# A decoder kernel: the MLP and the gate of the delta rule put into one unrolled stage

### What does this kernel compute?

```python
def _L0_ffn_ref(hidden_states, gate_w, up_w, down_w, expert_weight, ln_gamma, ln_beta):
    logits = jnp.einsum('bsh,he->bse', hidden_states, gate_w)        # 8 experts
    routing_weights, _ = jax.lax.top_k(logits, 2)
    h = jnp.square(jax.nn.relu(jnp.einsum('bsh,hi->bsi', hidden_states, up_w)))   # 1024 wide
    shared_out = jnp.einsum('bsi,ih->bsh', h, down_w)
    moe_out = jnp.einsum('bsh,hd->bsd', hidden_states, expert_weight) * routing_weights.sum(-1, keepdims=True)
    y = shared_out + moe_out
    return (y - mean(y)) * rsqrt(var(y) + EPS) * ln_gamma + ln_beta

x = _layernorm(x + _L0_ffn_ref(x, ...))
# _L1_attn_ref(x, ...), the gated delta rule, begins with
beta = jax.nn.sigmoid(x @ w_b)                                       # 32 heads
g = -jnp.exp(a_log) * jax.nn.softplus(x @ w_a + dt_bias)
g = jnp.cumsum(g in chunks of 64)
qkv = x @ w_qkv
```

### Which lines change?

`stage_mlp` is gone, and the first block of `stage_delta` does both parts, with no loop: one list of events, which every engine walks in the same order. The unit after next enters behind the exit of a unit; the products of `up` of unit s+1 stand between the `down` products of unit s and its exit. Each weight has a semaphore of its own. The norms go tile by tile, and the scale by gamma is folded into the first one. Each half of a normed unit is transposed from its SBUF tile and multiplied by `wab`; GpSimd writes the second copy `xT`. The softplus and the sums go unit by unit. The rows are still stored to DRAM, where only the last norm of the delta rule reads them.

```diff
+                yield from enter(0) + wide(0)
+                for s in range(UNITS):
+                    if s + 1 < UNITS:
+                        yield from enter(s + 1)          # turn x2, mix x4
+                    if s:
+                        yield "decay", s - 1, 0
+                    yield from narrow(s)                 # down x4
+                    if s:
+                        yield "sum", s - 1, 0
+                    if s + 1 < UNITS:
+                        yield from wide(s + 1)           # up x8
+                    yield from leave(s)                  # flip, ab, flip, ab, soft
+                yield "decay", UNITS - 1, 0
+                yield "sum", UNITS - 1, 0
...
                 def _(pe):
-                    pe.wait_ge(weights_in, START + 16 * 6)
-                        pe.wait_ge(x_in, START + turn * 16 + 16)
+                        elif what == "flip":
+                            pe.wait_ge(ln[1].out, START + s * TS + i * HALF + HALF)
+                            pe.wait_ge(yT_ready, START + max(s * 2 + i - 1, 0))
+                            for c in range(DC):
+                                for t in range(HALF):
+                                    last = pe.transpose(pt[i][...], y[u][:, i * HALF + t, c * P:c * P + P], ident[:, :])
+                        elif what == "ab":
+                            pe.wait_ge(yT_ready, START + s * 2 + i + 1)
+                            ... matmul(pab, yT[i], wab)
+                        elif what == "sum":
+                            pe.wait_ge(g_ready, START + s + 1)
+                            ... matmul(b, g[u], upto), matmul(pg, upto, g[u])
                 def _(act):
+                        elif what == "up":
+                            act.wait_ge(filled, full(event))
+                            act.wait_ge(h_ready, START + max(s * IC + i - 1, 0))
+                            act.activation(rl[i % 2][:, :], b[:, :], ACT.Relu).then_inc(rl_ready, 1)
+                        elif what == "flip":
+                            act.wait_ge(y_filled, START + s * 2 + i + 1)
+                            ... copy(yT[i], pt[i])
+                        elif what == "soft":
+                            act.wait_ge(ab_ready, START + s + 1)
+                            act.activation(eb[u][:, :, :], ab[u][:, :, 0:NV], ACT.Exp, scale=-1.0).then_inc(eb_ready, 1)
+                            act.wait_ge(abs_ready, START + s + 1)
+                            act.activation(ey[u][:, :, :], yabs[u][:, :, :], ACT.Exp, scale=-1.0).then_inc(ey_ready, 1)
+                            act.wait_ge(ey_ready, START + s + 1)
+                            act.activation(ly[u][:, :, :], ey[u][:, :, :], ACT.Ln, bias=ones[:, 0:1]).then_inc(ly_ready, 1)
                 def _(dve):
+                    dve.wait_ge(gamma_in, START + 16)
+                        elif what == "down":
+                            dve.tensor_tensor(r0[i][:, :], b[:, 0:D], moe[u][:, i, :], ALU.add).then_inc(ln[0].r, 1)
+                            norm_stats(dve, ln[0], ..., turn, 1)
+                            dve.scalar_tensor_tensor(out=centred[i], in0=r0[i], scalar=mv[0][i][:, 0:1], in1=gamma, op0=ALU.subtract, op1=ALU.mult)
+                            dve.wait_ge(ln[0].rstd, START + turn + 1)
+                            dve.scalar_tensor_tensor(out=r1[i], in0=centred[i], scalar=rstd[0][i], in1=xb[u][:, i, :], op0=ALU.mult, op1=ALU.add)
+                            norm_stats(dve, ln[1], ..., turn, 1)
+                            norm_apply(dve, ln[1], [y[u][:, i, :]], ..., turn, 1)
                 def _(pool):
+                        elif what == "up":
+                            pool.wait_ge(rl_ready, START + s * IC + i + 1)
+                            pool.tensor_tensor(h[:, i, :], rl[i % 2][:, :], rl[i % 2][:, :], ALU.mult).then_inc(h_ready, 1)
+                        elif what == "down":
+                            for j in PAIR:
+                                norm_rstd(pool, ln[j], [mv[j][i]], [var[j][i]], eps, power, [rstd[j][i]], s * TS + i, 1)
+                        elif what == "flip":
+                            ... tensor_copy(xT[:, c, ...], yT[i][:, c, :])
...
-    stage_mlp(nc, x[2], x[3], A)
-    stage_delta(nc, x[3], x[4], scan, xbuf, ytok, A)
+    stage_delta(nc, x[2], x[3], x[4], scan, xbuf, ytok, A)
```

More of the change, by code:

```diff
@@ L1736, in stage_delta @@
         with ExitStack() as ctx:
[L1737 to L1744 removed]
+            m = Mem(nc, ctx, "mlp")
@@ new lines, in stage_delta @@
+            I, E, RING = 1024, 8, 4
+            IC, PAIR, HALF = I // P, range(2), TS // 2
+            wm, wup, wdown = m.sb("wm", [P, DC, D + E]), m.sb("wup", [P, DC, I]), m.sb("wdown", [P, IC, D])
+            gamma, offset = m.sb("gamma", [P, D]), m.sb("offset", [P, D])
+            wab, upto = m.sb("wab", [P, DC, 2 * NV]), m.sb("upto", [P, P])
+            dt, alog, rate = (m.sb(n, [P, NV]) for n in ("dt", "alog", "rate"))
+            x = [m.sb(f"x{s}", [P, TS, D]) for s in range(UNITS)]
@@ new lines, in stage_delta @@
+            xb, moe, y = ([m.sb(f"{n}{u}", [P, TS, D]) for u in PAIR] for n in ("xb", "moe", "y"))
+            turned = [m.sb(f"turned{u}", [P, DC, N]) for u in PAIR]
+            gates, top = ([m.sb(f"{n}{u}", [P, TS, E]) for u in PAIR] for n in ("gates", "top"))
+            scale = [m.sb(f"scale{u}", [P, TS]) for u in PAIR]
+            rl, h = [m.sb(f"rl{j}", [P, N]) for j in PAIR], m.sb("h", [P, IC, N])
+            r0, r1, centred = ([m.sb(f"{n}{t}", [P, D]) for t in range(TS)] for n in ("r0", "r1", "centred"))
@@ new lines, in stage_delta @@
+            st, mv = ([[m.sb(f"{n}{j}{t}", [P, k]) for t in range(TS)] for j in PAIR] for n, k in (("st", 6), ("mv", 2)))
+            var, rstd, waiter = ([[m.sb(f"{n}{j}{t}", [P, 1]) for t in range(TS)] for j in PAIR] for n in ("var", "rstd", "waiter"))
+            yT = [m.sb(f"yT{j}", [P, DC, HALF * P]) for j in PAIR]
+            ab = [m.sb(f"ab{u}", [P, TS, 2 * NV]) for u in PAIR]
+            eb, eb1, ya, yn, yabs, ey, ly, yp, sp_, g = ([m.sb(f"{n}{u}", [P, TS, NV]) for u in PAIR] for n in
@@ L1752, in stage_delta @@
-            step, eb_ready, rate_ready, ey_ready, ly_ready = (m.sem(n) for n in ("step", "eb_ready", "rate_ready", "ey_ready", "ly_ready"))
-            g_ready, gsum_filled, gT_filled, gT_ready = (m.sem(n) for n in ("g_ready", "gsum_filled", "gT_filled", "gT_ready"))
-            ab_done = m.sem("ab_done")
+            bank = [m.ps(f"bank{k}") for k in range(RING)]
+            pt, pab, pg = [m.ps(f"pt{j}") for j in PAIR], m.ps("pab"), m.ps("pg")
+            x_in = m.sems("x_in", UNITS)
+            mixed_in, up_in, down_in, gamma_in, offset_in, gate_in = (m.sem(n) for n in ("mixed_in", "up_in", "down_in", "gamma_in", "offset_in", "gate_in"))
@@ new lines, in stage_delta @@
+            scan_out, stored = m.sem("scan_out"), m.sems("stored", 2)
+            filled, turned_ready, gates_ready, top_ready, scale_ready, moe_ready = (
+                m.sem(n) for n in ("filled", "turned_ready", "gates_ready", "top_ready", "scale_ready", "moe_ready"))
+            rl_ready, h_ready, xb_ready, centred_ready = (m.sem(n) for n in ("rl_ready", "h_ready", "xb_ready", "centred_ready"))
+            ln = [NormSems(m, j) for j in PAIR]
+            y_filled, yT_ready, xT_ready, ab_filled, ab_ready = (
+                m.sem(n) for n in ("y_filled", "yT_ready", "xT_ready", "ab_filled", "ab_ready"))
@@ new lines, in stage_delta, with order, enter, wide @@
+            step, abs_ready, ly_ready, ey_ready, rate_ready = (m.sem(n) for n in ("step", "abs_ready", "ly_ready", "ey_ready", "rate_ready"))
+            eb_ready, g_ready, gsum_filled, gsum_ready, gT_ready = (
+                m.sem(n) for n in ("eb_ready", "g_ready", "gsum_filled", "gsum_ready", "gT_ready"))
+            def order():
+                def enter(s):
+                    return [("turn", s, c) for c in range(DC)] + [("mix", s, t) for t in range(TS)]
+                def wide(s):
+                    return [("up", s, i) for i in range(IC)]
+                def narrow(s):
+                    return [("down", s, t) for t in range(TS)]
+                def leave(s):
+                    return [(what, s, j) for j in PAIR for what in ("flip", "ab")] + [("soft", s, 0)]
+                yield from enter(0) + wide(0)
[12 more added lines that the diff above has]
+                yield "sum", UNITS - 1, 0
@@ new lines, in stage_delta, with place, emptied @@
+            READER = {"turn": (turned_ready, DC), "mix": (moe_ready, TS), "up": (rl_ready, IC), "down": (ln[0].r, TS), "sum": (gT_ready, 1)}
+            fills = [event for event in order() if event[0] in READER]
+            number = {event: k for k, event in enumerate(fills)}
+            def place(event):
+                return bank[number[event] % RING]
+            def emptied(event):
+                k = number[event] - RING
+                if k < 0:
+                    return filled, START
```

(116 more changed lines are left out.)

369 lines of the change are left out of this document (104 added, 265 removed).

### What does the profiler show before the change?

The page is one execution under the profiler, slowest core; times in us unless marked ns, Lnnn a source line. Parts: engine busy times, 40 slices in busy tenths (PEclk is TensorE's granted clock), DMA queues, the critical chain, the costliest instruction groups (busy, mean ns, idle before and its releaser), DMA issues. The chain is left out here.

```text
span 3889.9 us, 101183 instructions
## 1 busy us (share of the span) xinstructions
PE 3301.8 (85%) x37346; PEld 2253.1 (58%) x37346; DVE 2436.1 (63%) x4488; ACT 1911.5 (49%) x5105; POOL 1954.1 (50%) x2800
## 2 busy tenths in 40 slices
PE   8998699675499999999999999999998188869990
PEld 6776466453266666666666666666666145446650
DVE  5554466232377777777777777777776368634446
ACT  1111255310266666666666666666665167635550
POOL 2232433231166665665655656555664337657772
PEclk9999799886699999999999999999999589989995
DMA  2000554100121111111112111111210367456655
GB/s 77 11 16 5 136 122 99 51 17 29 42 58 47 44 48 44 53 46 46 47 39 56 47 47 47 39 50 44 56 36 19 96 143 190 125 189 213 209 159 201
DMA packets 240609, 295.69 MB, mean 76 GB/s; under 512 B 59669, under 2 KB 204633, under 8 KB 233465
## 3 DMA queue, kind: packets, MB, share of 16 engines
q1 hardware_dynamic: 221720, 254.42, 23.5%
q0 software_dynamic: 18432, 34.96, 2.6%
HBM read 172.74 MB, written 132.12 MB: 78 GB/s over the span
## 5 line engine op out<-in xcount | busy, mean ns | idle before, releaser
L2128 PE MATMUL head_ring<-gd_xT,head_w 128*128 128x512 f32 x1024 | 518.2, 630 | 21.8 <-POOL head_eye L2561 19.9
L2536 POOL TENSOR_TENSOR head_V<-head_V,gd_ones 128x512 bf16<-128x512 f32 x128 | 133.0, 1040 | 474.5 <-DVE head_V L2409 474.5
L1615 POOL DMA_INDIRECT ytok<-exp_y,exp_cur x256 | 251.6, 983 | 124.8 <-issue 72.4
L2384 DVE SCALAR_TENSOR_TENSOR head_cb_V<-head_ring,head_taps,head_cb_V 128x504 f32<-128x504 f32 (+2 forms) x384 | 279.9, 729 | 12.2 <-ACT head_cb_V L2273 7.5
L2128 PEld LDWEIGHTS head_ring<-gd_xT,head_w 128*128 128x128 f32 x1024 | 179.8, 196 | 158.3 <-issue 129.0
L2247 PE MATMUL head_by<-head_wo,head_ogT 128*128 128x256 f32 x1024 | 258.4, 396 | 9.5 <-issue 6.0
L2137 PE MATMUL head_ring<-head_w,gd_xT 128*128 128x256 f32 x1024 | 258.2, 395 | 2.2 <-DVE head_cb_V L2384 2.2
L2415 DVE TENSOR_TENSOR head_Xs<-head_bx,head_join 128x512 bf16<-128x512 f32 x320 | 220.0, 688 | 61.9 <-PE head_bx L2169 55.9
L1059 DVE TENSOR_REDUCE cf_top<-cf_near 128x4 f32<-128x1024 f32 x128 | 155.3, 1219 | 89.6 <-PE cf_near L907 87.9
L2247 PEld LDWEIGHTS head_by<-head_wo,head_ogT 128*128 128x128 f32 x1024 | 187.0, 192 | 40.2 <-issue 14.6
L2310 ACT CAST head_Tt<-head_btt 128x512 bf16<-128x512 f32 x320 | 191.1, 597 | 36.8 <-PE head_btt L2177 35.8
(11 more groups left out here) (350 smaller groups left out, 9090.3 us busy)
## 6 DMA issues: line engine op xcount, KB each, us to landing
xbuf<-head_blank SPq DMA_DIRECT2D x64, 552.0 KB, 4.3
exp_xg<-xbuf SPq DMA_DIRECT2D x64, 552.0 KB, 5.2
head_gi<-scan SPq DMA_DIRECT2D x64, 256.0 KB, 5.4
ytok<-head_blank SPq DMA_DIRECT2D x64, 256.0 KB, 4.4
sum_yg<-ytok SPq DMA_DIRECT2D x16, 1024.0 KB, 7.0
moe_w<-moe_w SPq DMA_DIRECT2D x32, 384.0 KB, 3.2
cb_Q<-qd SPq DMA_DIRECT2D x48, 192.0 KB
cb_K<-kd SPq DMA_DIRECT2D x48, 192.0 KB
```

Source lines behind the costliest of these rows:

```text
L1615: pool.indirect_dma_start(ytok, bass.IndirectOffsetOnAxis(ap=cur[i % AHEAD][s][:, b:b + 1], axis=0), y[i % RESULTS][s][:, b, :], None, bou ...
L2128: last = pe.matmul(b[:, :], w[:, c, FEAT[what]], xT[:, c, n % UNITS * N:n % UNITS * N + N], start=c == 0, stop=c == DC - 1)
L2384: dve.scalar_tensor_tensor(out=out, in0=by_seq(bank_of(f, n))[:, :, 0:SEQ - s], scalar=taps[:, TAP[f], KS - 1 - s:KS - s], in1=out, op0=AL ...
```

### How long did it take before?

| What | Value |
|---|---|
| median of three runs | 3891.45 us |
| the profiled execution: time, span | 3891.68 us, 3889.9 us |
| granted clock of TensorE, mean | 0.927 |
| busy share of the span: PE, DVE, ACT, POOL | 85%, 63%, 49%, 50% |
| first transfer of the MLP stage, of the gate stage, of the head loop | 735.21, 934.95, 1013.56 us |

### Did it help?

The edit saved 1.8% of the run time.

With the change the kernel takes 3823.91 us (median of 4 runs, 3819.26 to 3826.32) against 3891.16 us before (4 runs): ratio 0.9824, interval 0.9807 to 0.9841, or 67 us less. The forecast was 3835 us, 3816 to 3859. The profiled execution took 3819.26 us, its span is 3817.5 us, its mean granted clock 0.936.

What follows compares the result with a forecast made beforehand. The 278 us stretch was held by TensorE in the MLP and latency in the gate; start 11, work 130 and 17, stalls 30 and 5, tail 22, boundary 12 sum to 227, 51 less, called 56: 3835 us, range 3816 to 3859.

Steps and rivals of the forecast that it cites:

- The bound of the stretch: First MLP transfer to head loop, 278 us: nothing else overlaps it, MLP bound by TensorE, gate by latency; losses come off the end.
- What TensorE has to do: MLP and gate products: 136 us become about 130 at full clock, the gate's 33 us about 17.
- 7 us gained: Start of the MLP: only transposes and mix move ahead, since the banks hold up back until gamma has come; 7 us gained.
- The stalls of the rounds: Exits and next entries: TensorE alternates with ScalarE and waits behind softplus; 10 us for each of three rounds, 5 us low clock.
- The tail: End of the stretch: the last unit's last norms, exit, softplus and sums are exposed, about 22 us.
- The boundary of 12 us: Between the last unit and the start of the head loop: 12 us.
- The sum of the terms, 227: First MLP transfer to head loop: 11 (start) + 130 + 17 + 30 + 5 + 22 + 12 is 227 us against 278.
- The 5 us taken off at the end: Whole stretch: some stalls fall under other work, so the gain was put at 56 us rather than 51.
- The way to the other side: In-order exits block TensorE, half clock for most of the stage: 147 us become about 290, kernel 3910 us; slower overall 0.03.
- The table loads: Softplus chain at the exits: two table loads of 1.28 us each if Exp and Ln evict each other.

### Why was the prediction right in direction and size, and where its terms were off?

The cause of the gain, outright: the kernel fell from 3891.16 to 3823.91 us (ratio 0.9824, interval 0.9807 to 0.9841), and the stretch from the MLP's first transfer to the head loop from 278.4 to 210.9 us. Of these 67.5 us the new order of the MLP alone brings 36.4: with the unrolled MLP and the old gate stage behind it that stretch took 242.0 us and the kernel 3859.96 us. (By that kernel's time the share is 30 us, 23 to 36 by the interval; the code behind the stretch, the same in all kernels, varies by 13 us.) The remaining 31.1 us come from the gate, which no longer reads its rows back through one buffer in a stage of its own. Of these, 16.0 us are the serial reloads: with four buffers and four loads at once behind the unrolled MLP the stretch took 226.0 us, and the old gate stage 62.6 in place of 78.8. The other 15.1 us no run splits; in the trace of the unrolled MLP with the old gate stage 12.1 us pass between the issue of the last store (893.76) and the first gate transpose (905.82), a boundary and a first reload that the changed kernel does not have. That the gate's products stand between those of the MLP brings nothing: with all exits (the gate's work on a unit) moved behind the MLP the stretch took 207.3 us and the kernel 3821.44 us.

**The bound of the stretch held.** The prediction said that nothing else overlaps the stretch, so that what it loses comes off the end. It lost 67.5 us, and the time 67; that the two agree so closely is in part luck, as the code behind the stretch varies by more than their difference.

**What TensorE has to do was sized right.** 130 us at full clock for the MLP and 17 for the gate were forecast. With the exits last, the MLP's products took 129.7 us at a clock of 1.00, 124.6 of them busy, with 5 us more (at full clock) of transposes and mix products (those with the expert weight and the router) ahead. A unit's gate work is 3.3 us and its sums 1.3, 18.4 for four units. The 17 had been halved from 33 us, read in a stretch that reaches into the head loop; the gate's own products before, at low clock, are 29.7 us.

**The MLP's own gain was in the sum, but not named.** The prediction got its total by putting TensorE's work at full clock and a list of stalls in place of the measured 182 us up to the last down product; it never said what had made them so long. The trace of before has it: TensorE waits 17.7 us for h (the squared relu, made by GpSimd) and 10.0 us for the moe copies (the mix products, scaled by ScalarE), the long ones followed by products at low clock. GpSimd, in order, stands in the norms of one unit while the squares of the other are due, and VectorE works at four tiles of norms while the mix chain of the next turn is due:

```profile
802.95 0.61 POOL L83 TENSOR_TENSOR mlp_var<-mlp_mv,mlp_eps 128x1 f32<-128x1 f32 x4 [4.67 <-DVE mlp_mv L76]
...
805.64 6.07 POOL L1394 TENSOR_TENSOR mlp_h<-mlp_rl 128x512 f32<-128x512 f32 x6
...
806.77 0.60 ACT L1337 ACTIVATE mlp_rl<-mlp_bank 128x512 f32<-128x512 f32 x1 [9.04 <-POOL mlp_h L1394]
...
838.62 3.90 DVE L92 TENSOR_SCALAR mlp_y<-mlp_r,mlp_mv,mlp_rstd 128x256 f32<-128x256 f32 x4 [0.99 <-POOL mlp_rstd L86]
...
842.44 0.15 DVE L1348 COPY mlp_gates<-mlp_bank 128x8 f32<-128x8 f32 x1
```

GpSimd waits 4.7 us for VectorE inside the norms, and six squares follow behind their roots; ScalarE's relu waits 9.0 us for them. VectorE reads the router's product, made by 833.5, only at 842.44, behind the last of the four norms. With the MLP unrolled these waits are 2.4 and 4.3 us in place of 17.7 and 10.0, and from the last down product to the next stage it is 14.1 us in place of 18.2: 25.1 of the 36.4 us; low clock behind the waits is among the rest. Put back one at a time into the unrolled MLP, of 163.2 us, norms four tiles at a time cost 10.4 us (1.2 of them ahead of any norm) and two turns of two units 13.6 us. The two give at most 24.0 of the 36.4 us. The other 12.4 us are not shown by a run of their own. Some 2.9 of them are the earlier start of the products; that the two make each other worse is argued from the waits of the two-turn kernel, 2.2 and 4.3 us in place of 7.9 and 10.0 with both; what folding gamma into the first norm brings (VectorE's four products by gamma took 4.9 us) was not measured by itself. No kernel with both undone was run.

**"7 us gained" at the start was too much.** The prediction counted transposes and mix products moved ahead as time won. With TensorE waiting for all weights again the first `up` run (the MLP's wide products) began 5.9 us later and ended 2.9 us later, and the stretch took 211.7 us, 0.8 more; the medians, 3828.24 and 3823.91 us, are 4.3 apart, with runs that overlap. `up` waits for gamma's transfer anyway, through VectorE and the banks, and in the changed kernel TensorE, idle for 3.4 us before it, began it at half clock: 16.91 us for a run that takes 13.90 at full clock.

**The stalls of the rounds were sized too large: 30 us and 5 of low clock, against 19.** A round is what stands between a unit's exit and the down products of the next. From the last `up` product to the next unit's first down product it is 16.1, 17.4 and 4.7 us; the work in it at full clock is 8.2, 8.2 and 3.3 us. So 7.9, 9.2 and 1.4 us are lost, low clock included. The first two are near the 10 forecast; the third round has no entry behind its exit, so its softplus holds nobody up. The prediction counted three entries behind exits where the order has two. That the softplus makes the wait was right: behind the transposes and mix products of the entering unit instead of ahead of them, it made the stretch 4.7 us shorter. Of the 9.8 us of waits 6.6 went, but 3.5 us came back as a wait for banks which VectorE had not read and 1.3 at the last norms.

**The tail and the boundary.** 22 us were forecast for the last unit, beyond 4 us of its gate products: 26. From the last down product to the store of scan it is 19.8 us. The boundary of 12 us was 12.3. The sum of the terms, 227, was 16 us above the 210.9 measured: 16 too much in the rounds, 6 in the tail, and small terms of the other sign, 7 together (the start 12.4 in place of 11, the gate's work 1.4, the first `up` run at half clock 3, the last down run 1.7; less than 1 is a wait in the second unit's entry). The 5 us taken off at the end, since "some stalls will fall under other work", were right in sign. What is left between the 56 us forecast and the 67.5 lost is the same error of the rounds and the tail.

**The way to the other side did not come.** It was TensorE at half clock for most of the stage. The mean granted clock from 752 to 842 and from 842 to 914 is 0.91 and 0.93. Around the first exit it does fall (0.70 from 802 to 819): the gate products of its second half take 1.94 us where those of its first half take 1.08, the level of 1.2 in place of 2.4 GHz. The price named for this rival, 3910 us, does not follow either: its 143 us on top of the sum of 227 make a stretch of 370 us, 92 longer than before. The Trainium skill, "TensorE: Matmul & The Clock Gate", section "What's actually happening", says that the gate knows these two levels only and that idleness brings the lower; the traces agree, with 128x512 instructions 0.85 or 0.43 us apart.

**The table loads came as feared.** The prediction allowed two of 1.28 us for each unit if Exp and Ln evict each other. The lines of the changed kernel show four loads at Ln and three at Exp, against one at Ln in the gate stage before:

```profile
L1726 ACT ACT_TABLE_LOAD x4 | 5.1, 1283 | 0.1
...
L1722 ACT ACT_TABLE_LOAD x3 | 3.8, 1283 | 0.1
```

In each exit but the first, the Exp load has ended when the rows for the Exp come from VectorE, so only the load at Ln lies in the softplus's chain. The Trainium skill, "ScalarE: Activation LUTs", section "What ACT_TABLE_LOAD costs", gives 1283 ns for a load and another 1380 ns for a drain. The trace agrees with the 1283 and not with the drain: the last Exp ends at 928.91, the load runs from 928.93 for 1.28 us, and Ln starts at 930.22. Its section "Table sets: the hidden batching unit" names a set that holds both functions, so that one load would do; no run here tries it.

### What carries over to other kernels?

An engine that walks its work in order delays everything behind a long dependent piece: look in the trace for the squares, copies or reads that stand behind a norm or a softplus on the same engine, not at the norm. Where a kernel gains from merging two stages, ask first how much of the gain lies in each stage alone: here better order in one (36 us) and three early loads in the other (16 us) gave most of it without any merging. And interleaving latency-bound work into a stage that keeps TensorE busy gained nothing here, where TensorE walks through it in order: the gate's work cost 49 us in one piece behind the MLP, and 49.5 us spread between its products.

### What did the runs show of the hardware that was not expected?

- Starting TensorE early on a little work and letting it idle again was worth at most half of it: 5.9 us of earlier start of the long run were 2.9 us at its end, since it then began at half clock (16.91 in place of 13.90 us), and 0.8 us at the end of the stretch.
- The same run of 32 instructions, at the same place and on the same data, took 14.00 to 16.91 us in the seven kernels in which TensorE starts early. A reading of one trace can be off by that much.
- The part of the kernel that is the same in all variants, 2870 to 2883 us, differed by 13 us between profiled executions. The four runs of the changed kernel spread over 7 us, those with four loads over 2.
- Small gate products of 64 columns cost as much as transposes of 128: 8 instructions take 1.08 us at full clock, those of 128 columns 1.04 us, where 8 instructions of 264 columns take 1.9 us (3.80 us for 16).
